# Attention layer of an adaLN kernel: value products per chunk, and the second norm one batch earlier

## The chip, the cores and the metric

The kernel runs on one core of one Trainium2 chip. The metric is the device time of one execution in microseconds (us); lower is better. The core's engines are TensorE (PE, with its weight loads PEld), VectorE (DVE), ScalarE (ACT), GpSimd (POOL) and SyncE (SP, which only issues transfers here). Each runs its own instruction list in order, and they meet through semaphores.

## The reference, cut to what matters

Two transformer layers on x of 32 batches x 256 tokens x 128 channels. The change lies in the first layer's attention and in the norm and router behind it:

```python
h = _layernorm(x) * (1 + ca) + sa
Q, K, V = proj(Wq, bq), proj(Wk, bk), proj(Wv, bv)        # 16 heads of 8
Qn = Q / jnp.maximum(norm(Q), EPS); Kn = K / jnp.maximum(norm(K), EPS)
attn = softmax(einsum('bhqd,bhkd->bhqk', Qn, Kn) / sqrt(dk))
head_outs = einsum('bhqk,bhkd->bhqd', attn, V) * (gate_static * gate_dynamic)
x = x + ga * (head_outs.reshape(B, T, D) @ Wo.T + bo)
h = _layernorm(x) * (1 + cb) + sb                         # "second norm"
logits = h @ gate_w + gate_b                              # router of 4 experts
entropy = softplus(relu(h @ dp_w1 + dp_b1) @ dp_w2 + dp_b2)
```

Then come four dense experts, a causal attention (second layer), and a routed mixture of 8 experts.

## The kernel before

The program is a row of stages with a barrier (`phase`) between them: `dense` (attention of layer 0, here from about 78 to 495 us), router and experts of layer 0, `causal` (attention of layer 1), and the routed blocks. Only `dense` is touched. Each engine has its own function of that name, and the order of the calls in it, written out by hand, is the order in which the engine works.

**The loop.** It runs over the 32 batches b. A batch has 16 heads; 8 chunks u of 2 heads each (`CH = 8`). For a chunk, PE writes the scores into one of two PSUM buffers `SP[u % 2]` (`score`, 4 matmuls, L1872), ACT takes the exponential into one of four buffers `pt[:, u % 4]` (`exp`, L749), and PE multiplies it with V into `OP` (`values`, L1889). A score of chunk u needs the exponential of chunk u-2 done, an exponential needs the values of chunk u-4 done.

**The values.** `values(b, j)` works on 4 heads, that is 2 chunks, at once. Each head has its own 32 columns of the array (`tile_position=(0, 32 * g)`, g = 0 to 3). For each of the two key halves k, four matmuls with g = 0 to 3 follow each other. A float32 matmul is two MATMUL instructions in the profile, so one call is 16 of them. It is issued after the scores of chunk 2j+3.

**What DVE, ACT, POOL and PE do besides, per batch.** DVE transposes `OP` (`tail_t`, two halves, L1180), normalises (`tail_n`, which ends in `aT`), PE multiplies with Wo (`tail_wo`, L1901), DVE adds bias, gain and x (`tail_w`, `tail_g`, `tail_x`), takes the statistics of the new x and, in even b, the variances of two batches (`variance`). POOL turns them into `rstd` by Newton steps (`deviation`, L577 to L608, in odd b). With that ACT makes the second norm (`normal`, L758), PE transposes it (`turn`, L1912), ACT scales it (`enter`, L769), POOL takes its low part (`low`, L613), PE multiplies with the router's weights (`router`, L1922), DVE reads that (`extra`, `depth`). These work on batch b-4 or b-5.

Ahead of the attention, for a batch to come: PE `project(b+3, t)` (L1858), DVE `take(b+3)`, ACT `square(b+3)` (L730), DVE `lengths(b+3)` (ends in a first guess, L1017), POOL `lengths(b+3)` (Newton, L577 to L583), in the next turn DVE `unit(b+2)` (L1164), ACT `high(b+2)` (L739, L740), DVE `low(b+2)` (L1173), and SP turns the result over by transposing transfers.

PE's `turn`, `project` with t = 0 and ACT's `enter` share one half of PSUM `M`; `router`, `project` with t = 1, `take` and `extra` share the other. So `turn` waits for `qkv` (what `take` sets), and `project` for `h` and `xin` (what `enter` and `extra` set).

Of the kernel before, what the change touches and what calls it, by code (L numbers as in the profile page):

```python
# [20 lines left out]
B, T, D = 32, 256, 128  # L21
P = 128
TT = T // P
NT = B * TT
H, DH = 16, 8
HG = 4
NJ = H // HG
# [12 lines left out]
CH = 8  # L40
# [22 lines left out]
def program(nc, a, out):  # L63
    ctx = ExitStack()
    with ctx:
# [81 lines left out]
        pt = sb("pt", [P, 4, 2, 512])  # L147
# [26 lines left out]
        qkv = sb("qkv", [P, 3, TT, D])  # L174
# [264 lines left out]
        def _(pool):  # L439
# [129 lines left out]
            def dense():  # L569

                s = att_s[0]

                def newton(y, x, t):

                    pool.drain()
                    for k in range(3):
                        pool.tensor_tensor(t, y, y, ALU.mult)  # L577
                        pool.drain()
                        pool.tensor_tensor(t, t, x, ALU.mult)
                        pool.drain()  # L580
                        pool.tensor_scalar(t, t, -0.5, 1.5, ALU.mult, ALU.add)
                        pool.drain()
                        last = pool.tensor_tensor(y, y, t, ALU.mult)  # L583
                        if k < 2:
                            pool.drain()
                    return last

                def lengths(b):

                    pool.wait_ge(s["guess"], b + 1)  # L590
                    newton(rn[:, b % 2], n2[:, b % 2], nt[:]).then_inc(s["rn"], 1)

                def place_v(b):

                    pool.wait_ge(s["qkv"], b + 1)
                    if b >= 3:
                        pool.wait_ge(s["pv"], CH * (b - 2))
                    pool.tensor_tensor(vsd[b % 3][:, :, :, 0:DH].rearrange("p t h d -> p (t h) d"),
                                       qkvd[b % 2][:, 2].rearrange("p t (h d) -> p (t h) d", d=DH),
                                       one_s[:, 0:T].rearrange("p (n d) -> p n d", d=DH), ALU.mult).then_inc(s["vs"], 1)  # L600

                def deviation(c):

                    at = slice(2 * TT * c, 2 * TT * c + 2 * TT)
                    pool.wait_ge(s["var"], c + 1)
                    newton(rstd[:, at], var[:, at], dev[:, at])
                    pool.drain()
                    pool.tensor_tensor(away[:, at], mean[:, at], rstd[:, at], ALU.mult).then_inc(s["stat"], 1)  # L608

                def low(n):  # L610

                    pool.wait_ge(s["h"], n + 1)
                    pool.tensor_tensor(h16[:, 1, n], hcur[:, n % 2, :], h16[:, 0, n], ALU.subtract).then_inc(s["low"], 1)  # L613

                def ln(b):

                    n = norm_s[0]
                    pool.wait_ge(n["stat"], 1 if b < 4 else 2)
                    if b >= 2:
                        pool.wait_ge(n["zT"], b - 1)  # L620
                    for t in range(TT):
                        k = slice(TT * b + t, TT * b + t + 1)
                        last = pool.tensor_scalar(z[:, b % 2, t, :], x_sb[:, TT * b + t, :], mean[:, k], rstd[:, k],
                                                  ALU.subtract, ALU.mult)
                    last.then_inc(n["z"], 1)

                for b in range(LNP):
                    ln(b)
                lengths(0)
                place_v(0)  # L630
                lengths(1)
                place_v(1)
                lengths(2)
                for b in range(B):
                    if b >= 3 and b % 2:
                        deviation((b - 3) // 2)
                    if b + 2 < B:
                        place_v(b + 2)
                    if b >= 5:
                        low(b - 5)  # L640
                    if b + 3 < B:
                        lengths(b + 3)
                    if 1 <= b <= CHUNKS:
                        weight_low(b - 1)
                deviation(B // 2 - 1)
                for n in range(B - 5, B):
                    low(n)

            def experts(l, E):
# [24 lines left out]
        def _(act):  # L674
# [46 lines left out]
            def dense():  # L721

                s = att_s[0]
# [55 lines left out]
                for b in range(B):  # L779
                    exp(b, 0)  # L780
                    exp(b, 1)
                    if b >= 4:
                        normal(b - 4)
                    exp(b, 2)
                    if b == 0:
                        sigmoid()
                    exp(b, 3)
                    if b + 2 < B:
                        high(b + 2)
                    exp(b, 4)  # L790
                    exp(b, 5)
                    if b + 3 < B:
                        square(b + 3)
                    exp(b, 6)
                    exp(b, 7)
                    if b >= 4:
                        enter(b - 4)
                    if b < CHUNKS:
                        weight_high(0, b)
                for n in range(B - 4, B):  # L800
                    normal(n)
                    enter(n)

# [201 lines left out]
        def _(dve):  # L1005
# [130 lines left out]
            def dense():  # L1136

                s = att_s[0]
# [131 lines left out]
                static_gate()  # L1270
                dve.drain()
                for b in range(B):
                    if b == 1:
                        dve.wait_ge(gate_in, 16 * HG)
                        dve.wait_ge(row_in, 16)
                    if b:
                        tail_t(b - 1, 1)
                        tail_n(b - 1)
                    if b >= 5:
                        extra(b - 5)  # L1280
                    if b + 2 < B:
                        unit(b + 2)
                    if b + 3 < B:
# [8 lines left out]
                        lengths(b + 3)  # L1292
                    if b:
                        tail_x(b - 1)
                    if b >= 5:
                        depth(b - 5)
                    if b:
                        dve.drain()
                        tile_stats(TT * (b - 1), TT)
# [8 lines left out]
                dve.drain()  # L1308
                tile_stats(NT - TT, TT)
                variance(B // 2 - 1)  # L1310
                for n in range(B - 5, B):
                    extra(n)
                    depth(n)

# [490 lines left out]
        def _(pe):  # L1805
# [42 lines left out]
            def dense():  # L1848
# [3 lines left out]
                def project(b, t):  # L1852

                    if b:
                        pe.wait_ge(s["qkv"], b)
                    if b >= 8:
                        pe.wait_ge(s["xin" if t else "h"], b - 7)
                    pe.matmul(M[:, t, 0:3 * D], hT[:, b * T + t * P:b * T + (t + 1) * P], wqkv[0][:],  # L1858
                              start=True, stop=True).then_inc(s["proj"], 1)

# [13 lines left out]
                                             start=True, stop=True, tile_position=(r0, 0))  # L1874
                    last.then_inc(s["score"], 1)

                def values(b, j):

                    if j == 0:
                        pe.wait_ge(s["vs"], b + 1)  # L1880
                    pe.wait_ge(s["exp"], CH * b + 2 * j + 2)
                    if b and j % 2 == 0:
                        pe.wait_ge(s["o"], 2 * b + j // 2 - 1)
                        if j:
                            pe.wait_ge(s["wr"], b)
                    c = (j % 2) * T
                    for k in range(TT):
                        for g in range(HG):
                            last = pe.matmul(OP[32 * g:32 * g + 32, j // 2, c:c + T],  # L1889
                                             vsd[b % 3][:, k, HG * j + g, :],  # L1890
                                             pt[:, 2 * (j % 2) + g // 2, g % 2, k * T:k * T + T],
                                             start=(k == 0), stop=(k == TT - 1),
                                             skip_group_check=True, tile_position=(0, 32 * g))
                    last.then_inc(s["pv"], 2)

                def tail_wo(b):

# [7 lines left out]
                def turn(n):  # L1905

                    pe.wait_ge(s["z"], n + 1)
                    pe.wait_ge(s["qkv"], min(n + 8, B))
                    if n:
                        pe.wait_ge(s["h"], n)  # L1910
                    for t in range(TT):
# [19 lines left out]
                for b in range(B):  # L1931
                    for u in range(CH):
# [6 lines left out]
                        score(b, u)  # L1939
                        if b == 0 and u == 2:  # L1940
                            pe.wait_ge(gl_in, 1)
                        if u % 2 and CH * b + u >= 3:
                            values((CH * b + u - 3) // CH, (u - 3) % CH // 2)
                        if u == 2 and b >= 5:
                            router(b - 5)
                        if u in (2, 4) and b + 3 < B:
                            project(b + 3, u // 2 - 1)
                        if u == 4 and b:
                            tail_wo(b - 1)
                        if u == 6 and b >= 4:  # L1950
                            turn(b - 4)
                values(B - 1, NJ - 1)
                tail_wo(B - 1)
                router(B - 5)
                for n in range(B - 4, B):
                    turn(n)
                    router(n)

# [443 lines left out]
```

## Time and profile before

| | |
|---|---|
| median of 3 runs | 1769.17 us (1755.4 to 1769.22) |
| profiled execution | 1769.17 us, span 1767.1 us |
| mean granted TensorE clock | 0.904 |
| busy over the span | PE 83%, DVE 72%, ACT 67%, POOL 50% |
| attention loop of layer 0, 78.5 to 474 us | 395.5 us: PE 336.1, ACT 337.2, DVE 310.9, POOL 210.6 us busy |

The profile is of one execution. Each row of a timeline has its start, its length, engine, line, operation and the tiles written and read; rows of one kind that follow each other are merged, with their count. In square brackets stands how long the engine had been idle before, and what released it. A busy share is an average over stages, so the reading below keeps to the loop. The time from one row's start to the next row's start is what an instruction takes of its engine; its length also holds the part that overlaps the next.

### The profile page before, as it was taken

The page shows a single profiled execution, that of the slowest core. Times are in us where ns is not written, and L with a number is a line of the kernel's source. Part 1 is how long each engine was busy: PE and PEld are TensorE (multiplying, and loading weights), DVE is VectorE, ACT ScalarE, POOL GpSimd, SP SyncE. Part 2 cuts the span into 40 slices and gives each one's busy share as a digit, 9 for nine tenths or more (in the row PEclk, how much of TensorE's full clock was granted, in tenths as well). Part 3 has the DMA queues.
Part 4 walks back from the last instruction along what each step waited for, and adds up shares of the span by engine and source line. Part 5 has one row for each costly group of instructions (what it writes and reads, how often), then busy time and mean ns, then how long its engine had stood idle before and what let it go on. Part 6 is the DMA issues. An engine that isn't in the chain of part 4 may idle for free.

```text
span 1767.1 us, 39931 instructions
## 1 busy us (share of the span) xinstructions
PE 1472.2 (83%) x12803; PEld 764.3 (43%) x12803; DVE 1280.1 (72%) x3451; ACT 1179.2 (67%) x2134; POOL 889.1 (50%) x1677
## 2 busy tenths in 40 slices
PE   5788888798769999599999999999999516999970
PEld 3233333334324444234444444444444305888860
DVE  7578878877668888456766777675878544787768
ACT  3788888878758989335556656655655535999960
POOL 6255556555313333324434448657466573566554
PEclk9799999978869999769999999998999657999995
DMA  6221222211169700112221223222122223222228
GB/s 160 75 49 42 44 40 47 46 40 39 24 239 386 257 1 1 66 36 49 41 49 39 37 44 78 56 48 62 38 59 57 76 88 116 83 81 86 83 77 257
DMA packets 238477, 141.20 MB, mean 80 GB/s; under 512 B 184162, under 2 KB 210658, under 8 KB 237252
## 3 DMA queue, kind: packets, MB, share of 16 engines
q1 hardware_dynamic: 227072, 119.72, 25.2%
q0 software_dynamic: 8640, 17.97, 3.1%
q8 instruction: 108, 1.77, 0.4%
q10 hardware_dynamic: 2564, 0.97, 0.2%
q14 instruction: 93, 0.76, 0.2%
HBM read 37.67 MB, written 58.98 MB: 55 GB/s over the span
## 4 chain that ended last, share of the span: by engine, by line
PE 38%; DVE 9%; issue 3%; POOL 2%; DVEq 1%; ACT 1%; DMA 1%; POOLq 1%; SPq 0%; ACTq 0%
PE OP L2134 9%; PE OP L2309 5%; PE SP L2294 5%; DVE mx L1328 5%; PE M L2097 5%; PE SP L2114 3%; PE M L2072 2%; PE M L2088 2%; PE M L2093 2%; POOL h_dram L492 1%; PE OP L2146 1%; PE M L2284 1%; DVE sq L1645 1%; PE M L2173 1%; POOLq L264 1%
## 5 line engine op out<-in xcount | busy, mean ns | idle before, releaser
L862 ACT ACTIVATE pt<-SP 128x768 f32<-128x768 f32 x256 | 207.4, 810 | 261.2 <-PE SP L2114 261.0
L1328 DVE TENSOR_REDUCE mx<-M 128x2 f32<-128x512 f32 (+1 forms) x384 | 258.3, 683 | 112.0 <-PE M L2097 108.8
L531 POOL TENSOR_SCALAR_AFFINE_SELECT pt<-pt 128x256 f32<-128x256 f32 x512 | 198.6, 412 | 274.1 <-ACT pt L862 272.3
L749 ACT ACTIVATE pt<-SP 128x1024 f32<-128x1024 f32 x256 | 249.8, 1039 | 16.7 <-PE SP L1872 16.6
L562 POOL DMA_INDIRECT y_dram<-hT,dest x142 | 142.0, 1000 | 112.0 <-DVE hT L1625 90.1
L963 ACT ACTIVATE pt<-SP,b 128x256 f16<-128x256 f32 x284 | 138.4, 487 | 60.8 <-PE SP L2294 52.9
L2134 PE MATMUL OP<-pt,vs 128*32 128x128 f32 (+1 forms) x1408 | 157.0, 349 | 4.7 <-POOL pt L531 4.7
L492 POOL DMA_INDIRECT h_dram<-hT,slot x128 | 130.7, 1021 | 58.8 <-issue 31.7
L655 POOL TENSOR_TENSOR st<-st,ksT 128x512 f32<-128x512 f32 x48 | 72.0, 1499 | 154.1 <-DVE ksT L1750 153.9
L1872 PE MATMUL SP<-shared 32*128 32x256 f16 x1024 | 106.4, 290 | 49.1 <-ACT pt L749 46.4
L964 ACT ACTIVATE vs<-SP,b 128x256 f32<-128x256 f32 x284 | 139.7, 492 | 0.0
L1619 DVE TENSOR_TENSOR pt<-vs,pt 128x256 f16<-128x256 f32 x284 | 112.8, 426 | 35.2 <-ACT vs L964 35.0
L2309 PE MATMUL OP<-shared,pt 128*128 x1704 | 130.3, 219 | 0.0
L2294 PE MATMUL SP<-ksT,shared 128*128 128x256 f16 x852 | 129.5, 276 | 0.0
L1733 DVE TENSOR_TENSOR pt<-vs,pt 128x512 f16<-128x512 f32 x128 | 104.7, 830 | 27.5 <-ACT vs L981 26.1
L2309 PEld LDWEIGHTS OP<-shared,pt 128*128 128x128 f16 x1704 | 107.1, 98 | 11.7
L2097 PE MATMUL M<-ksT,shared 24*128 24x128 f16 (+1 forms) x704 | 107.6, 254 | 0.0
L979 ACT ACTIVATE pt<-SP,b 128x512 f16<-128x512 f32 x128 | 88.0, 688 | 27.0 <-PE SP L1979 23.7
L1889 PE MATMUL OP<-pt,vs 128*32 128x256 f32 x1408 | 103.7, 416 | 0.3 <-ACT pt L749 0.3
L2134 PEld LDWEIGHTS OP<-pt,vs 128*32 128x32 f32 x1408 | 68.7, 113 | 73.8 <-issue 28.5
L577 POOL TENSOR_TENSOR nt<-rn 128x64 f32<-128x64 f32 x96 | 35.4, 369 | 125.6 <-DVE rn L1017 115.4
L1979 PE MATMUL SP<-hT,w 128*128 128x512 f16 x384 | 95.7, 386 | 0.0
(325 smaller groups left out, 3271.4 us busy)
## 6 DMA issues: line engine op xcount, KB each, us to landing
h_dram<-shared SPq DMA_DIRECT2D x8, 4488.0 KB, 33.4
hT<-h_dram SPq DMA_DIRECT2D x71, 132.0 KB
rows<-g_dram SPq DMA_DIRECT2D x4, 2048.0 KB, 7.6
pt<-y_dram SPq DMA_DIRECT2D x32, 256.0 KB, 3.6
x_sb<-in_x SPq DMA_DIRECT2D x8, 512.0 KB, 9.3
pt<-in_w SPq DMA_DIRECT2D x4, 1024.0 KB, 5.5
out<-x_sb SPq DMA_DIRECT2D x16, 256.0 KB, 3.0
shared<-st SPq DMA_TRANSPOSE x144, 2.4
```

What stands on the lines that cost most here:

```text
L492: pool.indirect_dma_start(out=h_dram, out_offset=bass.IndirectOffsetOnAxis(ap=slot[:, TT * b0 + t, k:k + 1], axis=0), in_=hrow[:, q % 2, t ...
L531: last = pool.affine_select(out=diag, in_=diag, compare_op=ALU.is_ge, fill=0.0, base=0, pattern=[[0, 2], [1, P]], channel_multiplier=-1)
L562: pool.indirect_dma_start(out=y_dram, out_offset=bass.IndirectOffsetOnAxis(ap=dest[:, g % XB, r:r + 1], axis=0), in_=ys[:, g % XB, r, :], ...
L749: act.activation(pt[:, u % 4], SP[u % 2][:], ACT.Exp, scale=SCALE).then_inc(s["exp"], 1)
L862: act.activation(pt[:, u % 4, :, 0:384], SP[u % 2][:, :, 0:384], ACT.Exp, scale=SCALE).then_inc(s["exp"], 1)
L963: act.activation(hid1[:, g % 2, f, 0, :], bank[f][:, 0:BLK], ACT.Relu, bias=bias, scale=1.0 / WSCALE)
L964: act.activation(relu[:, f, 0:BLK], bank[f][:, 0:BLK], ACT.Relu, bias=bias, scale=1.0 / WSCALE).then_inc(k["relu"], 1)
L1328: dve.tensor_reduce(to, M[:, k % 2, :].rearrange("p (j k) -> p j k", j=4 if k < 4 else 2), AX.X, ALU.max).then_inc(s["mred"], 1)
L2097: last = pe.matmul(v[:, n, :], qs3[b % 3][32 * g:32 * g + 3 * DH, j, q0:q0 + P], ks3[b % 3][32 * g:32 * g + 3 * DH, j, 0:kn], start=False, ...
L2134: last = pe.matmul(OP[32 * g:32 * g + 32, j // 2, c + q0:c + T], vs3[b % 3][:, k, HG * j + g, :], pt[:, u % 4, i, k * T:k * T + T - q0], s ...
L2294: last = pe.matmul(bank[f][:, 0:BLK], w16[1][:, 0, u, bass.ds(e * (F1 * P) + f * P, P)], hg[:, g % 2, v, :], start=(n == 0), stop=(n == 2))
L2309: last = pe.matmul(to[:, r, :], hid1[:, g % 2, f, v, r * P:(r + 1) * P], w16[1][:, 1, u, bass.ds(e * (F1 * P) + f * P, P)], start=False, s ...
```

## The change

Four things, all in `dense`:

1. PE `values` is called once a chunk instead of once for two: `values(b, u)` has 2 heads, so two matmuls of neighbouring column groups for each key half (8 MATMUL instructions), 8 calls a batch, each issued after the scores of chunk u+2. It waits for its own chunk's exponential and tells `pv` one at a time.
2. The second norm runs one batch earlier: ACT `normal(b-3)` and `enter(b-3)`, PE `turn(b-3)` and `router(b-3)`, POOL `low(b-4)`, DVE `extra(b-4)` and `depth(b-4)`. Three batches instead of four or five are left behind the loop.
3. ACT's order in a batch becomes exp 0, 1, 2, `high`, exp 3, 4, `square`, `normal`, exp 5, 6, `enter`, exp 7.
4. PE's order: both halves of `project(b+3)` after chunk 1, `turn` after chunk 5, `router` after chunk 7. DVE's `extra` goes to the head of its turn, before `tail_t(b-1, 1)`.

```diff
@@ POOL dense
-                    if b >= 5:
-                        low(b - 5)
+                    if b >= 4:
+                        low(b - 4)
...
+                low(B - 4)
                 deviation(B // 2 - 1)
-                for n in range(B - 5, B):
+                for n in range(B - 3, B):
                     low(n)
@@ ACT dense
                     exp(b, 0)
                     exp(b, 1)
-                    if b >= 4:
-                        normal(b - 4)
                     exp(b, 2)
                     if b == 0:
                         sigmoid()
-                    exp(b, 3)
                     if b + 2 < B:
                         high(b + 2)
+                    exp(b, 3)
                     exp(b, 4)
-                    exp(b, 5)
                     if b + 3 < B:
                         square(b + 3)
+                    if b >= 3:
+                        normal(b - 3)
+                    exp(b, 5)
                     exp(b, 6)
+                    if b >= 3:
+                        enter(b - 3)
                     exp(b, 7)
-                    if b >= 4:
-                        enter(b - 4)
...
-                for n in range(B - 4, B):
+                for n in range(B - 3, B):
@@ DVE dense
                 for b in range(B):
+                    if b >= 4:
+                        extra(b - 4)
...
                     if b:
                         tail_t(b - 1, 1)
                         tail_n(b - 1)
-                    if b >= 5:
-                        extra(b - 5)
...
-                    if b >= 5:
-                        depth(b - 5)
+                    if b >= 4:
+                        depth(b - 4)
...
-                for n in range(B - 5, B):
+                for n in range(B - 4, B):
@@ PE dense
-                    if b >= 8:
-                        pe.wait_ge(s["xin" if t else "h"], b - 7)
+                    if b >= 7:
+                        pe.wait_ge(s["xin" if t else "h"], b - 6)
...
-                def values(b, j):
-
-                    if j == 0:
+                def values(b, u):
+
+                    if u == 0:
                         pe.wait_ge(s["vs"], b + 1)
-                    pe.wait_ge(s["exp"], CH * b + 2 * j + 2)
-                    if b and j % 2 == 0:
-                        pe.wait_ge(s["o"], 2 * b + j // 2 - 1)
-                        if j:
+                    pe.wait_ge(s["exp"], CH * b + u + 1)
+                    if b and u % 4 == 0:
+                        pe.wait_ge(s["o"], 2 * b + u // 4 - 1)
+                        if u:
                             pe.wait_ge(s["wr"], b)
-                    c = (j % 2) * T
+                    j = u // 2
                     for k in range(TT):
-                        for g in range(HG):
+                        for i in range(2):
+                            g = 2 * (u % 2) + i
+                            c = (j % 2) * T
                             last = pe.matmul(OP[32 * g:32 * g + 32, j // 2, c:c + T],
                                              vsd[b % 3][:, k, HG * j + g, :],
-                                             pt[:, 2 * (j % 2) + g // 2, g % 2, k * T:k * T + T],
+                                             pt[:, u % 4, i, k * T:k * T + T],
                                              start=(k == 0), stop=(k == TT - 1),
                                              skip_group_check=True, tile_position=(0, 32 * g))
-                    last.then_inc(s["pv"], 2)
+                    last.then_inc(s["pv"], 1)
...
-                    pe.wait_ge(s["qkv"], min(n + 8, B))
+                    pe.wait_ge(s["qkv"], min(n + 7, B))
...
-                        if u % 2 and CH * b + u >= 3:
-                            values((CH * b + u - 3) // CH, (u - 3) % CH // 2)
-                        if u == 2 and b >= 5:
-                            router(b - 5)
-                        if u in (2, 4) and b + 3 < B:
-                            project(b + 3, u // 2 - 1)
+                        if CH * b + u >= 2:
+                            values((CH * b + u - 2) // CH, (u - 2) % CH)
+                        if u == 1 and b + 3 < B:
+                            for t in range(TT):
+                                project(b + 3, t)
                         if u == 4 and b:
                             tail_wo(b - 1)
-                        if u == 6 and b >= 4:
-                            turn(b - 4)
-                values(B - 1, NJ - 1)
+                        if u == 5 and b >= 3:
+                            turn(b - 3)
+                        if u == 7 and b >= 3:
+                            router(b - 3)
+                values(B - 1, CH - 2)
+                values(B - 1, CH - 1)
                 tail_wo(B - 1)
-                router(B - 5)
-                for n in range(B - 4, B):
+                for n in range(B - 3, B):
                     turn(n)
                     router(n)
```

## Rows read from the trace of the kernel before

**Rows 1.** Busy time by stage, whole loop, causal stage, low-clock stretch; columns stand first.
```profile
core 0: us, PE busy (x) PEld busy (x) DVE busy (x) ACT busy (x) POOL busy (x), PEclk, DMA share, GB/s
78.50:474.00 395.50, 336.12 (x3468) 144.96 (x3468) 310.90 (x891) 337.23 (x470) 210.64 (x603) 0.91 0.21 42
800.00:1200.00 400.00, 380.95 (x3317) 184.54 (x3318) 285.51 (x684) 234.37 (x397) 207.74 (x435) 1.00 0.23 48
...
216.00:228.00 12.00, 12.00 (x82) 5.20 (x78) 8.24 (x21) 7.74 (x11) 6.24 (x23) 0.56 0.07 16
```

**Rows 2.** Timeline of ACT, batch 16: start, length, line, idle before.
```profile
284.97 0.63 ACT L739 ACTIVATE st<-qkv 128x512 f16<-128x512 f32 x1 [2.09 <-DVE qkv L1164]
...
286.02 1.92 ACT L749 ACTIVATE pt<-SP 128x1024 f32<-128x1024 f32 x2
287.83 0.63 ACT L730 ACTIVATE sq<-shared 128x512 f32<-128x512 f32 x1
288.35 1.94 ACT L749 ACTIVATE pt<-SP 128x1024 f32<-128x1024 f32 x2
...
292.87 0.92 ACT L758 ACTIVATE z<-x_sb,away,rstd 128x128 f32<-128x128 f32 x2
```

**Rows 3.** Timeline of PE, batch 17.
```profile
292.49 0.66 PE L1922 MATMUL M<-wx,hcur 128*128 128x68 f32 x4
292.99 0.86 PE L1858 MATMUL M<-wqkv,hT 128*128 128x384 f32 x2
293.78 0.39 PE L1872 MATMUL SP<-shared 32*128 32x256 f16 x4
294.10 1.07 PE L1889 MATMUL OP<-pt,shared 128*32 128x256 f32 x16
295.11 0.39 PE L1872 MATMUL SP<-shared 32*128 32x256 f16 x4
...
297.17 0.61 PE L1901 MATMUL OP<-wo,aT 128*128 128x128 f32 x4
297.71 0.39 PE L1872 MATMUL SP<-shared 32*128 32x256 f16 x4
...
299.37 0.44 PE L1912 MATMUL M<-ident,z 128*128 128x128 f32 x2
```

**Rows 4.** Timeline of PE, one burst of values; asked from start, then from later.
```profile
277.93 1.07 PE L1889 MATMUL OP<-pt,vs 128*32 128x256 f32 x16
...
278.38 0.61 PE L1889 MATMUL OP<-pt,vs 128*32 128x256 f32 x8
```

**Rows 5.** Timeline of PE, causal stage: a burst of two column groups, likewise.
```profile
1007.94 0.84 PE L2134 MATMUL OP<-pt,vs 128*32 128x256 f32 x8
...
1008.40 0.39 PE L2134 MATMUL OP<-pt,vs 128*32 128x128 f32 x4
...
1008.72 0.59 PE L2072 MATMUL M<-wqkv,hT 128*128 128x384 f32 x1
```

**Rows 6.** Timeline of DVE, from the end of batch 16's `take` to 17's `unit`.
```profile
286.15 1.29 DVE L1173 TENSOR_TENSOR st<-qkv,st 128x512 f16<-128x512 f32 x2
...
288.49 0.69 DVE L1154 TENSOR_REDUCE n<-sq 128x64 f32<-128x512 f32 x1 [0.53 <-ACT sq L730]
...
289.80 0.20 DVE L1017 TENSOR_SCALAR rn<-rn 128x64 int32<-128x64 int32 x1
...
293.07 1.31 DVE L1180 STREAM_TRANSPOSE oT<-OP 128x512 f32<-128x512 f32 x2
...
296.23 0.67 DVE L1164 TENSOR_TENSOR shared<-shared,rn 128x512 f32<-128x512 f32 x1
```

**Rows 7.** Timeline of POOL, batches 14 and 15: Newton steps, then `deviation`.
```profile
265.43 0.50 POOL L577 TENSOR_TENSOR nt<-rn 128x64 f32<-128x64 f32 x1 [4.70 <-DVE rn L1017]
...
271.24 0.20 POOL L577 TENSOR_TENSOR dev<-rstd 128x4 f32<-128x4 f32 x1 [0.16 <-issue]
...
276.54 0.23 POOL L608 TENSOR_TENSOR away<-mean,rstd 128x4 f32<-128x4 f32 x1
```

**Rows 8.** Timeline of ACT behind the loop.
```profile
486.88 0.56 ACT L769 ACTIVATE hT<-M,modT 128x256 f16<-128x256 f32 x1 [5.85 <-POOL hT L613]
```

## Prediction, made before the changed kernel ran

> **What bounds the kernel now.** I read the busy time by stage first, then one batch of the loop on each engine, then the single bursts of values. The reader is to see in [rows 1] that no engine is full in the loop: PE 336.1, ACT 337.2 and DVE 310.9 of 395.5 us. For 32 batches that is 12.36 us a batch, of which ACT works 337.2 / 32 = 10.5. ACT's one long pause stands ahead of `high` [rows 2]: 2.09 us until DVE's `unit` is there. So a batch is set by a ring: `high`, two exponentials, `square` on ACT, then DVE from `lengths` (288.49) to the end of `unit` (296.90) [rows 6], then the next `high`. PE follows with slack. Its price list, start to start [rows 3]: score 0.32, one burst of values 1.01 (294.10 to 295.11), router 0.50, one half of project 0.79, `tail_wo` 0.54, turn 0.44 by its length. A batch of before is 8 x 0.32 + 4 x 1.01 + 0.50 + 1.58 + 0.54 + 0.44 = 9.66 us, so PE has 2.7 us a batch to spare at full clock.
>
> **Values per chunk.** Each call now has half the matmuls but the same sequence in time. The 16 instructions of a burst of before are four rounds of four, one instruction for each column group: asked from 278.38 on, 8 of the 16 are left, so two rounds took 0.45 us [rows 4]. The causal stage already works with two groups: of its 8 instructions 4 are left at 1008.40, so its first two rounds, of only two instructions each, took 0.46 us [rows 5]. A round lasts as long with two groups as with four. The new burst keeps four rounds over the same 256 columns, and there are 8 bursts a batch in place of 4. I price it as the burst of before, 1.0 us. Bounds: 0.90 for twice the 0.45 and nothing around it, 1.01 from [rows 3]; I take 1.0, because the causal burst, whose last two rounds have half the columns, took 0.78 to the next instruction (1007.94 to 1008.72), which is 0.46 for the wide rounds, half of that for the narrow ones, and 0.09 more: what stands around the rounds is paid once a burst, not once a matmul.
>
> The Trainium skill ("TensorEngine Tiling (Array Packing)", Key Properties) says that a change of tiling mode drains the engine. By it the change would pay four more times a batch for going from score tiles to value tiles and back; without that cost a burst would be 0.9 and the result about 1805 instead of the number below. The rows (about 0.1 us around the rounds) bear the rule out.
>
> PE's batch is then 9.66 - 4.04 + 8.0 = 13.6 us, against a pitch of 12.36. The 2.7 us that were free are gone and PE becomes the bound. This is the main term.
>
> **The order around it.** Clock zero is the end of the last values of batch b-1. PE: project 1.58, three times score and values 3.96, `tail_wo` 0.54 (ends 6.1), score and values 1.32: it comes to `turn(b-3)` at 7.4. That needs `normal(b-3)`: DVE's last `tail_t` and `tail_n` and `unit`, from half way through the pair at 293.07, that is 293.72, to 296.90, 3.2 us [rows 6]; then on ACT [rows 2] `high` 1.05, two exponentials 1.81, `square` 0.52: 6.6, and `normal` 0.92: 7.5. So PE waits 0.1 there in every batch: 13.7.
>
> In odd b `normal(b-3)` also needs the variances of its own pair, from `deviation` in the same turn of POOL. Before, it had a batch more. DVE's `tail_w` can't start before `tail_wo` ends at 6.1; with 0.4 for it, and 3.3 from `low` to the guess (286.15 to 290.00 without the 0.53 of waiting) [rows 6], the guess stands at 9.8. Newton takes 265.43 to 271.24 = 5.8, `deviation` 271.24 to 276.77 = 5.5 [rows 7]. So it ends at 9.8 + 5.8 + 5.5 - 13.7 = 7.4, `normal` at 8.4, and `turn` waits 1.0: an odd batch is 14.6. Behind POOL's `deviation` stand `place_v` and `low`, which nobody needs yet. Mean 14.15.
>
> The rest costs nothing. `extra` ahead of `tail_t` waits for the router's product, which PE issues before the last two bursts of values that `tail_t` needs anyway; it is covered by them, and would cost 0.3 without. Both `project` halves need `enter(b-4)` and `extra(b-4)`, a turn old by then. `high` one exponential earlier has only 3.2 us of DVE ahead of it; ACT stops there, but PE has its scores 2 to 4 and values 0 to 2 to do meanwhile, and meets ACT only at `turn`. If that cover were gone, the wait would be up to [rows 2]'s 2.09 us. DVE waits about 1.8 us for `tail_wo` (4.3 to 6.1), with `low`, `lengths` and `tail_t` queued behind. From the guess at 9.8 to the next `tail_t` it needs 3.1 us in an even b (290.00 to 293.07), then 0.65 and `extra` 0.3: 13.8, just behind the 13.7 of PE. SP gets its four transposes a batch no later than now, with most of a batch before their scores.
>
> **The sum.** The loop: three first batches without second norm, about 13.0 each, 39.0; b = 3 to 28, 26 x 14.15 = 368; three last ones without project, 13.6 - 1.6 = 12.0 each, 36. Together 443 against 395.5: +47.5. Behind the loop, ACT's `enter(29)` at 486.88 waited for POOL's `low`, queued behind the last `deviation` [rows 8]. In the new order `enter(29)` comes before that wait and only two batches follow: 0.8 for the wait and 0.9 for the instruction saved, -1.7. The total is +46. The profiled execution took 1769.17, which is also the median of the three runs (span 1767.1 and 2.1 around it): 1815 us.
>
> **The clock.** In the loop the granted clock is 0.91 of 2.4 GHz, in the causal stage, where PE works 381 of 400 us, 1.00; in 216 to 228 it was mostly at 1.2 GHz and PE full for all 12 us [rows 1]. With PE at 96% the loop resembles the causal stage, so my sum is at full clock. The Trainium skill ("TensorE: Matmul & The Clock Gate", Part 1) says that the slow state is the default and that activity lifts it; the causal stage agrees (0.95 busy, 1.00 granted).
>
> **The rivals.**
> - *DVE late in even batches.* Its chain ends 0.1 us behind PE's; some longer steps (the reduce and guess beside a busy POOL) make it 0.7. 13 x 0.7 = 9: 1824. Chance 0.15.
> - *Cheaper bursts or `deviation` in time.* Bursts at 0.9 take 4 x 0.1 off what follows `turn`, 10 us; no wait for `deviation` takes 13 x 0.9 = 12: about 1803. For it speaks only that POOL may get its guess earlier. Chance 0.10.
> - *The clock stays as uneven as now.* At 0.91, work bound by PE grows by 1 / 0.91 - 1 = 10%, on 443 us, less the stalls that absorb some: +40, 1855. Against it stands the causal stage. Chance 0.11.
> - *No change.* PE costs too little to bind: that needs a burst under (12.36 - 5.62) / 8 = 0.84 us, below even the 0.90 of its rounds. The ring of `high` to `unit` then stays: 1767. Chance 0.04.
> - *Faster.* Bursts of neighbouring chunks use different column groups; if the later overlapped the earlier across the score between them, a burst would cost 0.5 and PE keep its slack, while `tail_t` gets its last values half a burst sooner. The ring could give back half of ACT's pause before `high`: (395.5 - 337.2) / 32 = 1.8, half of it on 29 batches, 26 us: 1741. It decides below a burst of 0.84. In [rows 5] two groups show no such gain. Chance 0.02.
> - The forecast itself: 0.58.
>
> **How the numbers follow.** Slower by over 1% (about what a measurement of this kernel can tell from no change) is all but the last two rivals: 0.94; within 1%: 0.04; faster: 0.02. The low end of the range goes a little under the cheaper case, 1795; the high end takes in a part of the clock's case, 1850.
>
> **What would show it.** In the changed kernel's profile: bursts of 8 value instructions, about 1.0 us each to the next instruction; their busy time near twice the present one; PE over 90% busy in the loop; ACT's exponentials waiting for scores (now hardly ever) and not PE for ACT; a pitch of 14.6 in odd and 13.7 in even batches; `normal` waiting for POOL in odd ones, PE's `turn` for `normal`; the granted clock near 1.0; the loop about 48 us longer and everything behind it unchanged. A burst under 0.84 us, or a pitch near 12.4, would make me wrong.

## The result, and the profile after

The changed kernel takes 1810.16 us (median of 3 runs, 1807.91 to 1816.59) against 1769.17 (1755.4 to 1769.22). The ratio is 1.028, 95% interval 1.022 to 1.033: it is 2.8% slower. The forecast was 1815. The profiled execution of the changed kernel was the longest of its runs, 1828.18 us with a span of 1826.0.

Busy time in the loop (81.40 to 526.30), after, and the loop's costliest groups (line, engine, tiles, shapes, count | busy us, mean ns | idle before, releaser).

```profile
core 0: us, PE busy (x) PEld busy (x) DVE busy (x) ACT busy (x) POOL busy (x), PEclk, DMA share, GB/s
81.40:526.30 444.90, 429.10 (x3477) 181.69 (x3475) 310.07 (x897) 350.08 (x473) 207.44 (x605) 0.99 0.19 37
```

```profile
L750 ACT ACTIVATE pt<-SP 128x1024 f32<-128x1024 f32 x256 | 255.2, 1019 | 72.1 <-PE SP L1873 72.0
L1892 PE MATMUL OP<-pt,vs 128*32 128x256 f32 x1408 | 186.5, 387 | 0.0
...
L1892 PE MATMUL OP<-pt,shared 128*32 128x256 f32 x640 | 86.0, 390 | 0.0
```

The loop is 49.8 us longer (444.9 against 395.1 from the first exponential to the last values; the window of [rows 1] ends 0.4 us later). Most of the growth in busy time is PE's, 429.1 for the 336.1 of [rows 1]; ACT's is 350.1 for 337.2, while DVE and POOL do what they did. The 2048 value instructions are the same number as before and take 186.5 + 86.0 = 272.5 us. ACT now waits 72.0 us for scores (16.6 before).

One even batch on PE, after (batch 14; the first two bursts are the last of batch 13's values, issued behind the first scores of batch 14):

```profile
278.65 1.06 PE L1892 MATMUL OP<-pt,vs 128*32 128x256 f32 x8
279.64 0.39 PE L1873 MATMUL SP<-shared 32*128 32x256 f16 x4
279.96 1.06 PE L1892 MATMUL OP<-pt,vs 128*32 128x256 f32 x8
280.95 1.56 PE L1859 MATMUL M<-wqkv,hT 128*128 128x384 f32 x4
282.44 0.39 PE L1873 MATMUL SP<-shared 32*128 32x256 f16 x4
...
289.04 0.44 PE L1915 MATMUL M<-ident,z 128*128 128x128 f32 x2 [0.65 <-ACT z L759]
```

A burst with half the matmuls takes 0.99 us to the next instruction (279.96 to 280.95), where the full one took 1.01 [rows 3]. PE's only wait in the batch is the one for `normal` at `turn`, 0.65 us. Apart from it PE always has work at hand: it is the bound of the batch, and the chain through DVE and ACT to `normal` adds these 0.65 us.

The stages behind are cut at SP's transfer at each barrier. Times in us, from the profiled execution of each kernel:

| | before | changed | changed, second execution (e11) |
|---|---|---|---|
| first exponential to last values | 395.1 | 444.9 | 449.4 |
| from there to the barrier | 21.8 | 19.2 | 19.7 |
| experts | 228.0 | 227.2 | 227.8 |
| causal attention | 741.4 | 730.1 | 734.7 |
| routed blocks | 302.3 | 323.3 | 302.3 |

The causal stage, which no edit touches, takes 729 to 748 us over all the profiles of this case (731.2 for the kernel before in e13, 748.0 in e9), so its differences here tell nothing of the change.

### The profile page after: what moved, and what is told of

The parts are those of the page before. It is cut to its first block, busy times and chain, and to the rows that moved or that the text cites. A ratio compares the mean times of both kernels' runs of the same rounds, so it can differ in the third digit from the quotient of the medians.

```text
span 1826.0 us, 39932 instructions
## 1 busy us (share of the span) xinstructions
PE 1556.5 (85%) x12803; PEld 796.7 (44%) x12803; DVE 1284.0 (70%) x3451; ACT 1188.8 (65%) x2134; POOL 882.6 (48%) x1677
## 4 chain that ended last, share of the span: by engine, by line
PE 42%; DVE 12%; issue 6%; ACT 2%; DVEq 2%; POOL 2%; DMA 1%; POOLq 1%; SPq 0%; ACTq 0%; another core or an unknown queue 0%
PE OP L2138 8%; PE OP L2003 5%; PE M L2101 5%; PE SP L1983 4%; DVE mx L1329 4%; PE SP L2298 3%; PE SP L2118 2%; PE M L2076 2%; PE M L2097 2%; PE M L2092 2%; PE OP L2313 2%; DVE pt L1620 2%; POOL h_dram L492 1%; PE OP L2150 1%; PE M L1993 1%
## 5 line engine op out<-in xcount | busy, mean ns | idle before, releaser
L750 ACT ACTIVATE pt<-SP 128x1024 f32<-128x1024 f32 x256 | 255.2, 1019 | 72.1 <-PE SP L1873 72.0
L1892 PE MATMUL OP<-pt,vs 128*32 128x256 f32 x1408 | 186.5, 387 | 0.0
L2138 PE MATMUL OP<-pt,vs 128*32 128x128 f32 (+1 forms) x1408 | 151.0, 338 | 4.7 <-POOL pt L531 4.7
L1620 DVE TENSOR_TENSOR pt<-vs,pt 128x256 f16<-128x256 f32 x284 | 115.7, 428 | 49.8 <-ACT vs L965 25.0
L1873 PE MATMUL SP<-shared 32*128 32x256 f16 x1024 | 100.3, 274 | 3.6 <-ACT pt L750 3.5
L1892 PEld LDWEIGHTS OP<-pt,vs 128*32 128x32 f32 x1408 | 66.6, 109 | 72.0 <-ACT pt L750 19.6
L2138 PEld LDWEIGHTS OP<-pt,vs 128*32 128x32 f32 x1408 | 67.0, 110 | 69.5 <-issue 22.7
```

The lines of the kernel that those rows point to most:

```text
L750: act.activation(pt[:, u % 4], SP[u % 2][:], ACT.Exp, scale=SCALE).then_inc(s["exp"], 1)
L1620: dve.tensor_tensor(hid1[:, g % 2, f, 1, :], relu[:, f, 0:BLK], hid1[:, g % 2, f, 0, :], ALU.subtract).then_inc(k["lo"], 1)
L1892: last = pe.matmul(OP[32 * g:32 * g + 32, j // 2, c:c + T], vsd[b % 3][:, k, HG * j + g, :], pt[:, u % 4, i, k * T:k * T + T], start=(k == ...
L2138: last = pe.matmul(OP[32 * g:32 * g + 32, j // 2, c + q0:c + T], vs3[b % 3][:, k, HG * j + g, :], pt[:, u % 4, i, k * T:k * T + T - q0], s ...
```

## The experiments

"Loop" is the time from the first exponential to the last burst of values in the profile; pitch is the time from one batch's first exponential to the next one's.

**e1, the values alone.** The kernel before, with this edit and nothing else:

```diff
-                        if u % 2 and CH * b + u >= 3:
-                            values((CH * b + u - 3) // CH, (u - 3) % CH // 2)
+                        if CH * b + u >= 2:
+                            values((CH * b + u - 2) // CH, (u - 2) % CH)
```

(and the new body of `values`).

> The kernel before with the values per chunk alone; norm, ACT, DVE and POOL orders as before. Theory (PE's time for bursts of two column groups): PE's batch grows from 9.7 to 13.6 us, pitch 13.6 to 13.7, loop about 438 us in place of 395, total about 1810. Rival (the new order and the earlier norm are the cause): loop near 395, total near 1769.

Measured: 1803.1 us, ratio 1.022 (1.019 to 1.025). Pitch 13.4 and 13.8 in turn, loop 427.8:

```profile
80.60:508.40 427.80, 422.12 (x3466) 179.69 (x3468) 306.83 (x891) 343.05 (x468) 216.08 (x603) 1.00 0.20 39
```

PE is busy 422 of 428 us. This edit alone makes the loop 33 us longer and carries most of the result. The rival is out. The 13.8 stands in the odd batches, where PE waits for DVE's transpose of `OP`:

```profile
310.48 1.06 PE L1891 MATMUL OP<-pt,shared 128*32 128x256 f32 x8 [0.31 <-DVE oT L1180]
```

So about 0.4 us of every second batch, some 5 us of the 33, is this wait and not PE's time. The loop came 10 us under the expected 438: PE's batch without a wait is 13.4 instead of 13.6, since some of its steps are a few hundredths shorter than I had priced them (`turn` 0.37, from 289.04 to 289.41 in the changed kernel, not 0.44), and it is 12.6 to 12.7 until `turn` and `router` have set in.

**e2, the order alone.** The changed kernel with the old `values` and its old calls.

> The changed kernel with the values back in bursts of four column groups, one for two chunks; everything else as changed. Theory: PE's batch is back at 9.7 us, the pitch is set by the ring of high, two exponentials, square, DVE, unit: 12.0 to 12.7, loop 390 to 397, two us less behind it, total 1755 to 1769. Rival (order is the cause): loop near 445, total near 1810.

Measured: 1796.81 us, ratio 1.020 (1.016 to 1.023). My theory missed here: loop 430.9, not 390 to 397.

```profile
80.80:511.70 430.90, 348.88 (x3477) 150.75 (x3475) 306.74 (x897) 347.84 (x473) 209.28 (x605) 0.84 0.21 38
```

PE has 82 us without work in this loop and yet the loop is as long as e1's. The granted clock is 0.84. So the new order costs nearly as much as the new bursts, if it stands alone, and the two don't add up: 33 and 36 us, but 50 together. One batch on PE, from the end of one batch's last values (355.49) to the next one's (368.49):

```profile
355.49 1.80 PE L1859 MATMUL M<-wqkv,hT 128*128 128x384 f32 x4
...
360.81 0.39 PE L1873 MATMUL SP<-shared 32*128 32x256 f16 x4 [1.03 <-ACT pt L750]
...
363.00 0.69 PE L1913 MATMUL M<-ident,z 128*128 128x128 f32 x2 [0.80 <-ACT z L759]
363.62 0.90 PE L1873 MATMUL SP<-shared 32*128 32x256 f16 x8
364.45 1.94 PE L1890 MATMUL OP<-pt,shared 128*32 128x256 f32 x16
...
368.49 1.56 PE L1859 MATMUL M<-wqkv,hT 128*128 128x384 f32 x4
```

PE comes to `turn` 7.5 us behind the last values, which is the figure that the prediction had for `normal`; from batch 6 on this piece takes 7.5 to 8.3. Then it works on at the lower clock, with a burst of 1.94: from `turn` to the next last values it takes 5.5 here and 6.0 in the mean (5.0 to 6.8), where the same steps at full clock are 3.7 (0.37 + 0.34 + 1.01 + 0.59 + 0.34 + 1.01). That is an estimate from the rows at full clock, and by it the clock costs 2.3 us a batch on the very path that sets the batch. Without it the mean of 13.8 (batches 3 to 28) would be about 11.5, less than the 12.6 of the kernel before. So the loss of e2 is, by this estimate, the clock's and not that of the order's own chain; what else would bind at 11.5 no run shows.

**e3, half of each product.** The changed kernel, `for k in range(1)` in `values`.

> The changed kernel, its values only over the first of the two key halves (the second half of the product is left out): still 8 bursts a batch with the same waits, but two rounds each. Theory (the time of the rounds binds): burst 0.55 us, PE's batch 10.0, pitch back at 12.0 to 12.7, loop 385 to 400. Rival (the number of bursts and their waits bind, not their length): pitch stays above 13, loop above 425.

Measured: 1839.64 us in one execution, slower than the changed kernel though PE has less to do; loop 466.6, batches of 14.8 in the mean. By the numbers the rival came in (pitch above 13, loop above 425), but not by its reason, that the number of bursts binds. The timeline of PE shows why:

```profile
305.17 0.63 PE L1892 MATMUL OP<-pt,vs 128*32 128x256 f32 x4
305.73 0.71 PE L1904 MATMUL OP<-wo,aT 128*128 128x128 f32 x4
...
308.64 0.44 PE L1915 MATMUL M<-ident,z 128*128 128x128 f32 x2 [1.25 <-ACT z L759]
309.01 0.39 PE L1873 MATMUL SP<-shared 32*128 32x256 f16 x4
...
313.03 1.07 PE L1892 MATMUL OP<-pt,vs 128*32 128x256 f32 x4
314.03 0.60 PE L1873 MATMUL SP<-shared 32*128 32x256 f16 x4
314.56 1.07 PE L1892 MATMUL OP<-pt,vs 128*32 128x256 f32 x4
315.56 2.36 PE L1859 MATMUL M<-wqkv,hT 128*128 128x384 f32 x4
```

The burst is 0.56 us at 2.4 GHz (305.17 to 305.73), as expected. But PE waits 1.25 us at `turn` and goes on at 1.2 GHz soon after, where the same burst takes 1.00 (313.03 to 314.03). The granted clock over the loop is 0.77. The slow piece lies from `turn` to the last values and `project`, on the very path that leads to the next `normal`: 6.9 us to the end of the last values (308.64 to 315.56), where the same steps at full clock would be 4.5 (estimate: 0.37, four scores of 0.32, four bursts of 0.56, 0.59). So e3 confirms the length of the half burst, and is no clean test of what binds the changed kernel; half bursts in the old order were not tried.

**e4, the old bursts twice.** The kernel before with `for k in (0, 1, 0, 1)` in `values`.

> The kernel before with each burst of four column groups computed twice into the same place (the second overwrites the first): 4 bursts of 8 rounds, about 1.9 us each, no other edit. Theory (PE time alone, whatever its form): PE's batch 9.7 + 4 x 0.87 = 13.1 us, pitch 13.1 to 13.4, loop 420 to 430. Rival (waiting chunk by chunk, or two groups at a time, matters, not PE's time): loop near 395.

Measured: 1773.43 us in one execution, loop 400.3.

```profile
81.10:481.40 400.30, 398.72 (x5516) 199.85 (x5516) 309.37 (x891) 346.22 (x470) 209.16 (x603) 1.00 0.23 42
```

The pitch is 12.7 in every batch from the ninth to the 29th (before: 12.0 and 12.7, with three of 15.2), PE is busy 398.7 of 400.3 us: PE's time alone binds, as the theory has it, though the loop itself is nearer to the rival's 395. The size was off, 12.7 for 13.1. The timeline of PE has most of the reason:

```profile
306.53 0.40 PE L1872 MATMUL SP<-shared 32*128 32x256 f16 x8
306.87 1.93 PE L1889 MATMUL OP<-pt,shared 128*32 128x256 f32 x32
308.73 0.39 PE L1872 MATMUL SP<-shared 32*128 32x256 f16 x4
```

Two calls of scores in a row take 0.34 us together (306.53 to 306.87), hardly more than one alone: even and odd chunks lie in different row groups of the array. With a burst between all of them, as in the changed kernel, that is lost too. The clock, 1.00 in place of 0.91, gave back what three slow batches had cost: the mean of batches 3 to 28 is 12.64, before 12.63.

**e6, order alone, bursts twice.** e2 with the edit of e4: the same order, but PE too busy for the clock to fall.

> The order-only kernel (e2), with each burst of four column groups computed twice into the same place, as in e4. Theory (e2 lost its time to the granted clock, which fell because PE was less busy; at full clock the new order costs about 0.5 us a batch): under 20 us of the loop at 1.2 GHz, pitch 12.9 to 13.4 against 12.6 of e4, loop 405 to 420, which is less than e2's 431 although PE does more. Rival (the new order is slow by its own chain, whatever the clock): the added work comes on top, loop 431 or more.

Measured: 1805.1 us in one execution, loop 431.7, pitch 13.4 and 13.8, clock 1.00. The loop is the rival's number (431 or more), though not by its reason: the added 3.5 us of PE work a batch did not come on top (431.7 against 430.9 of e2), which fits a clock that gave back as much. At full clock and with doubled bursts the order costs 1.0 us a batch over e4 (13.68 against 12.64 over batches 3 to 28), twice what I had expected. The timeline shows where:

```profile
316.65 0.71 PE L1902 MATMUL OP<-wo,aT 128*128 128x128 f32 x4
317.95 0.39 PE L1873 MATMUL SP<-shared 32*128 32x256 f16 x4 [0.59 <-ACT pt L750]
```

PE waits 0.59 (odd batches; 1.12 in even ones) ahead of the scores of chunk 5, for the exponential of chunk 3, which now stands behind `high`. The new order closes a ring through PE: last values of b-1, `tail_t`, `tail_n`, `unit`, `high`, exp 3 or `normal`, then PE's rest of the batch up to its last values. Two of the doubled bursts stand on this ring, behind `turn`. It is 13.4 us in the odd batches (last values 312.64 to 326.03, `turn` at 320.14); with these two bursts computed once, 0.86 less each, it would be 11.7, an estimate that agrees with the 11.5 of e2. So the 1.0 is the price of the order with doubled bursts, and can't be carried over to bursts computed once.

**e7, e9, e8: the ring of the kernel before.** e9 is the kernel before with `square` one exponential earlier; e7 is the kernel before with two of its four bursts computed twice, as filling; e8 is both.

```diff
                     exp(b, 4)
-                    exp(b, 5)
                     if b + 3 < B:
                         square(b + 3)
+                    exp(b, 5)
```

> The kernel before, with two of its four bursts a batch computed twice (0.87 us each, 1.7 us of PE time a batch, which fits into its 2.7 us of slack). Theory: the clock stays at 2.4 GHz as in e4, PE does not bind, the three batches of 15.2 go: pitch 12.3, loop 382 to 392, total 3 to 12 us under before. Rival (clock is not worth it): loop 395 or more.

> The kernel before with ACT's square one exponential earlier and nothing else. Theory: the same shorter ring, less what the clock takes: loop 365 to 390. Rival (the ring is not the bound): loop 395.

> e7 with ACT's square one exponential earlier (right behind exp 4). Theory (the ring high, two exponentials, square, DVE, unit sets the batch of before): the ring loses 0.9 us, pitch 11.4 to 11.8, loop 360 to 378, total 20 to 30 us under before. Rival (ACT's or DVE's own work is the bound): pitch stays at 12.2.

| | median us | ratio (95%) | loop | clock in it |
|---|---|---|---|---|
| e7 | 1762.78 | 1.000 (0.997 to 1.002) | 390.4 | 1.00 |
| e9 | 1754.02 | 0.993 (0.989 to 0.996) | 376.8 | 0.96 |
| e8 | 1751.78 | 0.993 (0.989 to 0.997) | 380.6 | 0.99 |

e9 shows that the ring I had read in [rows 2] and [rows 6] did set the odd batches of before: 0.9 us less in it, and they go from 12.0 to 11.3. The even ones go from 12.7 to 12.4 only, so there another chain was close behind. e7 keeps the clock up and gains 5 us in the loop, too little to measure in the total; e8 falls short of the expected 360 to 378 and adds nothing to e9. What holds the even batches of e9 is POOL:

```profile
278.61 1.08 DVE L1164 TENSOR_TENSOR qkv<-qkv,rn 128x512 f32<-128x512 f32 x1 [1.30 <-POOL rn L583]
```

**e10: e9 with POOL's `deviation` behind `place_v` and `low`.**

```diff
-                    if b >= 3 and b % 2:
-                        deviation((b - 3) // 2)
                     if b + 2 < B:
                         place_v(b + 2)
                     if b >= 5:
                         low(b - 5)
+                    if b >= 3 and b % 2:
+                        deviation((b - 3) // 2)
```

> e9 with POOL's deviation behind place_v and low in the odd batches. Theory: in e9 the even batches (12.4) are held by POOL's Newton steps, which come late because POOL is full in the odd ones; wide POOL operations no longer run beside DVE's guess there, which gives some of it back: even batches 11.9 to 12.4, loop 368 to 377, total 0.75 to 1.3% under before. Rival (POOL's amount of work binds, not its order): pitch as in e9, loop 377, about 0.75% under before.

Measured: 1749.24 us, ratio 0.992 (0.988 to 0.996), loop 380.3, even batches 12.0 to 13.5. The loop did not get shorter than e9's, and the intervals of the totals can't be told apart. That is what the rival says, but the granted clock in the loop is 0.91 here and 0.96 in e9, so whether POOL's order or its amount of work binds stays open.

**e12: the same POOL edit in the changed kernel.**

> The changed kernel with POOL's deviation behind place_v and low, so that it ends 1.3 to 1.7 us later. Theory (deviation has 0.3 us to spare before normal in odd batches; even batches are held by wide POOL operations running beside DVE's low, guess and unit): normal waits for POOL in odd batches, which take 14.6 to 15.0 in place of 13.7; even ones come down from 14.3 to 13.7 to 14.0. Rival (POOL's order does not matter to the ring): 13.7 and 14.3 as before.

Measured: 1871.19 us in one execution, loop 509.1. The even batches are at 13.7 (in the first half; 15.4 later), as expected. The odd ones are at 17.1 to 20.1, not 14.6 to 15.0. ACT waits for POOL, then PE for ACT, then the clock is gone (timelines of ACT and PE, and busy time by stretch):

```profile
320.08 0.88 ACT L759 ACTIVATE z<-x_sb,away,rstd 128x128 f32<-128x128 f32 x2 [1.63 <-POOL away L608]
```

```profile
321.01 0.44 PE L1915 MATMUL M<-ident,z 128*128 128x128 f32 x2 [2.23 <-ACT z L759]
321.39 0.61 PE L1873 MATMUL SP<-shared 32*128 32x256 f16 x4
321.92 1.92 PE L1892 MATMUL OP<-pt,vs 128*32 128x256 f32 x8
```

```profile
317.00:321.00 4.00, 1.78 (x16) 0.77 (x15) 3.17 (x8) 2.37 (x6) 2.17 (x7) 1.00 0.15 32
321.00:334.00 13.00, 12.99 (x66) 4.93 (x68) 4.25 (x16) 6.15 (x8) 4.97 (x14) 0.61 0.16 32
```

ACT's wait of 1.63 us is a little over the 1.0 to 1.4 that the theory gave; in four of the six odd batches from 3 to 13 it is 1.4 to 1.7, in batches 3 and 5 it is 2.4 and 2.7. PE's of 2.23 is followed by bursts at half the speed (1.92 long, 1.06 in the changed kernel) for most of 13 us. These two batches (15 and 16) take 18.7 and 15.4 us, 6.7 more than twice 13.7: about 2 are the wait, the rest is the clock.

**e11 and e13: both kernels once more.**

> The changed kernel itself once more, for the stages behind the touched one. Theory (they are not changed by it): attention stage again near 445 us loop, routed blocks 302 to 304 us as in all other profiles, not 323. Rival (the change delays the blocks): 323 again.

> The kernel before itself once more, to see how much of its loop hangs on the granted clock of one execution. Theory (its PE has slack, and the clock falls now and then): loop 388 to 400, between 40 and 110 us of it at 1.2 GHz, in other places than before; pitch 12.0 and 12.7 where the clock is full. Rival (the drops stand where the program puts them): the batches of 15.2 us are again the same three.

The changed kernel: 1814.97 us, and its routed blocks took 302.3, so the 323.3 of the first profile was of that execution, not of the change. The kernel before: 1761.48 us, loop 393.7 at a clock of 0.92. Its batches of 15.2 and 15.3 us are now the 8th and the 26th, where they were the 12th, 24th and 26th: the 26th comes again and the others don't. Two executions can't say what decides the place; in sum the two loops agree (393.7 and 395.1).

## Why the prediction was right, and where it was not

- **The bursts, the main term.** I had 1.0 us a burst of two column groups; it is 0.99. PE's batch was to go to 13.6; e1, where nothing else changes, gives 13.4 in the batches in which PE does not wait. The list's sum for before was too high, though: e4's 12.67 less its four added 0.86 leaves 9.2 us for a batch of before, not 9.66, mostly because two scores in a row take 0.34 and not 0.64. The single bursts lose that overlap, so the step from old to new bursts is 4.2 us (13.4 less 9.2), not 3.96. That PE then binds, with ACT waiting for scores, is what the profile after and e1 show.
- **The loop.** Predicted 443 us, measured 444.9 and 449.4. Batches 3 to 28: predicted 14.15, measured 14.16 in the first profile and 14.33 in e11. That the first agrees to 0.1% is luck in part, since the next point was wrong inside and two batches of 16.6 and 17.1 are in the mean.
- **The step that failed: which batches wait, and for what.** I had written "an odd batch is 14.6" because of `deviation`, and even ones 13.7. In the steady loop it is the other way round: odd batches 13.7, even ones mostly 13.9 to 14.4. `deviation` comes in time. The first profile has it (POOL, then ACT, batch 15):

```profile
296.68 0.20 POOL L577 TENSOR_TENSOR dev<-rstd 128x4 f32<-128x4 f32 x1 [0.16 <-issue]
...
301.34 0.20 POOL L608 TENSOR_TENSOR away<-mean,rstd 128x4 f32<-128x4 f32 x1
```

```profile
301.80 0.87 ACT L759 ACTIVATE z<-x_sb,away,rstd 128x128 f32<-128x128 f32 x2
```

  It took 4.9 us (296.68 to 301.54) where I had read 5.5 from [rows 7], and it began 1.4 us behind the last values (295.24) where my sum had 9.8 + 5.8 - 13.7 = 1.9, since the even batch before it took 14.3 and not 13.7. So it ended 0.26 us ahead of `normal`. It is that near: in batches 3 and 5, where POOL also has the weights' low parts to do, PE waits 2.2 and 1.7 us at `turn` and the batches take 16.6 and 17.1 (part of it at the lower clock, with bursts of 1.7 to 1.8 us behind the wait), and e12 brings the wait back in all odd batches by moving `deviation`. "`deviation` in time" was half of a rival to which I had given 0.10.
- **The even batches**, where I had 0.1 us of waiting and found 0.65 in batch 14. The chain from the last values to `high` is 3.79 us there (280.95 to 284.74) and 3.18 in batch 15 (295.24 to 298.42). DVE in both batches, and POOL in batch 14:

```profile
283.62 1.08 DVE L1165 TENSOR_TENSOR qkv<-qkv,rn 128x512 f32<-128x512 f32 x1
...
297.73 0.65 DVE L1165 TENSOR_TENSOR shared<-shared,rn 128x512 f32<-128x512 f32 x1
```

```profile
283.26 0.32 POOL L583 TENSOR_TENSOR rn<-rn,nt 128x64 f32<-128x64 f32 x1
283.54 0.61 POOL L598 TENSOR_TENSOR vs<-qkv,ones 128x256 f32<-128x256 f32 x1
284.11 1.12 POOL L613 TENSOR_TENSOR hT<-hcur,hT 128x256 f16<-128x256 f32 x1
```

  `unit` takes 1.08 us beside POOL's `place_v` and `low`, which run from 283.54 on, and 0.65 beside `deviation`. That is 0.43 of the 0.61 us between the two chains; of the rest, most is that `unit` starts 0.16 us later behind DVE's last transpose, right after POOL's last Newton step (283.26 and 0.32). My 3.2 came from a `unit` of the second kind [rows 6]. This was the rival "DVE late" in size, though not in place. That the even batches of e12 fall to 13.7 once POOL's order is turned fits; `unit` takes 0.65 there, on the same buffer `qkv` (334.30), so the buffer is not the cause. Which of the two operations slows it wasn't tried apart.
- **"The rest costs nothing"** holds for `extra` and for the place of `project`. The new order as a whole was to cost 14.15 - 13.6 = 0.55 us a batch. In the changed kernel it costs 14.16 - 13.56 = 0.6 over e1, or 0.8 in e11. About 0.14 of it is in PE's own steps, which I had priced as before: `tail_wo` takes 0.64 (286.37 to 287.01) and `router` 0.59 (292.03 to 292.62), now that each stands alone between scores and bursts, where e1 has 0.55 and 0.50 beside a `project`. What I had not seen is what the order does to the clock when PE has time to wait: e2 loses 36 us of the loop, by the estimate above all of it to the lower clock. In the changed kernel the long bursts keep PE busy, the clock is at 0.99, and the order is cheap.
- **Behind the loop** -1.7 predicted, -2.6 and -2.1 measured.
- **The clock.** I had forecast about 1.0 and it is 0.99, against 0.91 [rows 1]. So the change gets back some of what it costs.
- **The total** was 5 us high against the median, less than the distance between single runs of one kernel (1755 to 1776 for the kernel before, over all its runs). This too is luck in part: the loop came 2 to 6 us longer than forecast, and the causal stage, which the forecast kept as it was, took 11 and 7 us less than in the profile of before (730.1 and 734.7 for 741.4), by its own spread.

## What to carry to other kernels

Column groups of the array only pay while all of them are fed: a burst costs its rounds, not its matmuls, so cutting a burst of four groups into two of two doubles it. Before an order is made finer, compare PE's batch with the pitch; here the slack was 2.7 us by my list (3.1 by e4) and the finer bursts asked for 4.0. And a chain that is tightened through an engine with slack should be judged together with what PE does meanwhile: a wait of 0.8 to 2 us ahead of work on that chain may cost it twice, once for itself and once in the clock (2.3 us a batch in e2).

The best kernels found are e8, e9 and e10, 0.7 to 0.8% faster than before (all three intervals lie below 1, and they can't be told apart); e9 is the simplest: the old bursts, and one exponential less in the ring ahead of `square`.

## What the runs showed of the hardware that I had not expected

- Less work made the kernel slower: e3 does half of the value products and is 25 us above the changed kernel in e11 (1839.64 and 1814.97, one execution each), with a granted clock of 0.77 in the loop against 0.99. More work was nearly free: e4 computes 128 bursts twice, 0.86 us each, and the loop grows by 5; PE's busy time grows by 63 us only (398.7 against 335.8), since the higher clock shortens the rest.
- The drops cost by where they fall. The kernel before had a clock of 0.91 and shows it in three batches of 15.2 in place of 12.0, each with a shorter one behind it (11.6 to 12.2); e2 had 0.84 and stood at 13.8 us a batch, because its slow pieces lie on the ring. The Trainium skill ("TensorE: Matmul & The Clock Gate", Part 1) calls the slow state the default that activity lifts; with PE busy 422 of 428 us (e1) the clock was 1.00, with 349 of 431 (e2) it was 0.84, which agrees.
- What runs on POOL changes the time of DVE's operations, and the other way round: DVE's `unit` takes 0.65 us beside POOL's operations on 4 elements a partition (0.20 us each) and 1.08 when it starts beside those on 256; POOL's `low` takes 1.12 there and 0.67 in e12 (332.61), where it ends before `unit` starts.
